# First LayerNorm's rows turned by VectorE in 32x32 blocks and placed by DMA, one period ahead, in a macaron FFN and gated delta-rule kernel

## The edit

For the first LayerNorm alone the TensorE transposes and ScalarE's copy out of PSUM are gone. ScalarE normalizes into hb with the columns in another order, VectorE transposes each 32x32 block into hx, the DMA queue of SyncE writes hx to a DRAM tile (park) and reads it back in four transfers that put each block in its place in h1T. In h1T the eight feature blocks are interleaved, so that the FFN's stationary operand is read with a step of eight elements. Statistics, rstd, normalize and the turn are done for n2 = p + 2, a period earlier than before, with one more x buffer. At the start the bias and the first x are loaded after the fourth of the eight FFN weight blocks instead of after the last, and the other weights' loads on GpSimd's queue wait for the sixth block instead of the fourth.

```diff
-XB = 6
+XB = 7
+    park = nc.dram_tensor("park", [128, C], BF16, kind="Internal").ap()
-        hT = {k: sb("hT" + k, [128, 8, 128], BF16) for k in "123"}
+        hT = {k: sb("hT" + k, [128, 8, 128], BF16)[:, :, :] for k in "23"}
+        h1T = sb("h1T", [128, C], BF16)
+        hT["1"] = h1T[:, :].rearrange("q (m c) -> q c m", c=8)
+        hx = sb("hx", [128, C], BF16)
...
 (TensorE)
-                if live(n1):
-                    e.wait_ge(s_z, upto(a))
-                    e.wait_ge(s_hb["1"], upto(n1))
-                    transposes("1", n1)
                 if live(q):
                     e.wait_ge(s_EE, 6 * q + 5)
                     e.wait_ge(s_St, 5 * q + 3)
                     p_level(q, 4)
...
-                    e.wait_ge(s_hT["1"], upto(n1))
+                    e.wait_ge(s_get, 64 * upto(n1))
                     token_major("f10", n1, hT["1"], wf, 0)
...
 (VectorE)
+            def turn_blocks(n):
+                e.wait_ge(s_hb["1"], upto(n))
+                e.wait_ge(s_put, 16 * n)
+                e.transpose(out=hx[:, :].rearrange("q (j a c) -> q j c a", j=4, c=8),
+                            in_=hb["1"][:, :].rearrange("q (j c b) -> q j c b", j=4, c=8)).then_inc(s_hx, 1)
...
+                if cb == 6:
+                    first_stats(0)
...
-                if live(n1):
-                    e.wait_ge(ldx[n1 % XB], 16 * (n1 // XB + 1))
-                    for nh in range(2):
-                        e.bn_stats(out=st["1"][:, nh * 6:(nh + 1) * 6], in_=xr[n1 % XB][:, nh * 512:(nh + 1) * 512])
-                    stats("1", n1)
+                if live(n2) and n2 >= 2:
+                    first_stats(n2)
...
                 if live(a):
                     decay_rest(a)
+                if live(n2) and n2 != 1:
+                    turn_blocks(n2)
                 if live(q):
                     attn_of(q, 0)
...
+                if n2 == 1:
+                    first_stats(1)
+                    turn_blocks(1)
...
 (ScalarE)
+            def normalize_first(n):
+                e.wait_ge(s_rs["1"], upto(n))
+                e.wait_ge(s_hx, upto(n - 1))
+                e.activation(out=hb["1"][:, :].rearrange("q (j c b) -> q c j b", j=4, c=8),
+                             in_=xr[n % XB][:, :].rearrange("q (c j b) -> q c j b", j=4, c=8), func=Act.Identity,
+                             scale=rs["1"][:, 1:2], bias=rs["1"][:, 2:3]).then_inc(s_hb["1"], 1)
...
-                if live(n1):
-                    evict_hT("1", n1)
...
 (GpSimd)
-            e.wait_ge(ldwf[3], 16)
+            e.wait_ge(ldwf[5], 16)
...
 (SyncE)
             for cb in range(8):
                 e.dma_start(out=stage[cb], in_=dr["ffn_WT"][cb * 128:(cb + 1) * 128, :]).then_inc(ldwf[cb], 16)
+                if cb == 3:
+                    load_x(0)
+                    e.dma_start(out=brow[:, :], in_=dr["ffn_b"][:, :]).then_inc(ldb, 16)
+            def put_blocks(n):
+                e.wait_ge(s_hx, upto(n))
+                e.wait_ge(s_get, 64 * n)
+                e.dma_start(out=park[:, :], in_=hx[:, :]).then_inc(s_put, 16)
+            def get_blocks(n):
+                e.wait_ge(s_put, 16 * (n + 1))
+                if n > 0:
+                    e.wait_ge(s_dfull[bank_of("f11", n - 1)], nth("f11", n - 1) + 1)
+                for j in range(4):
+                    e.dma_start(out=h1T[32 * j:32 * (j + 1), :].rearrange("b (i w) -> b i w", i=4),
+                                in_=park[:, j * 256:(j + 1) * 256].rearrange("(i b) w -> b i w", i=4)).then_inc(s_get, 16)
...
+                if live(n1) and n1 > 0:
+                    get_blocks(n1)
                 if live(a):
                     spread_taps("ckv", a, 8, 1)
                     spread_taps("cq0", a, 0, 2)
...
                 if live(a):
                     spread_taps("cq1", a, 4, 3)
+                if live(n2) and n2 > 0:
+                    put_blocks(n2)
```

More of the change, by code:

```diff
@@ L226, in build_program @@
         s_taps = {first: sem(f"s_taps{first}") for first in (8, 0, 4)}
+        s_hx, s_put, s_get = [sem(n) for n in ("s_hx", "s_put", "s_get")]
         s_x1, s_x3 = [sem(n) for n in ("s_x1", "s_x3")]
@@ L246, in live @@
             return 0 <= n < NT
-        PERIODS = range(-1, NT + 4)
+        PERIODS = range(-2, NT + 4)
         DENSE = [("kv", 0), ("q0", 0), ("wp0", -3), ("ckv", 0), ("wp1", -3), ("q1", 0), ("cq0", 0), ("f10", 1),
@@ L268, in build_program @@
         WFB = [D[0], D[1], O[0], O[1]] * 4
-        stage = [xb[:, :]] + [xr[i][:, :] for i in range(1, XB)] + [
-            dg[:, 0:2048].bitcast(F32), taps[:, :, :].rearrange("q g w -> q (g w)")[:, 0:2048].bitcast(F32)]
+        stage = [xb[:, :]] + [xr[i][:, :] for i in range(1, XB)] + [dg[:, 0:2048].bitcast(F32)]
         def rp(ap):
@@ L485, in pe_program @@
             for p in PERIODS:
-                a, n1, q, s, w = p, p + 1, p - 1, p - 2, p - 3
+                a, n1, n2, q, s, w = p, p + 1, p + 2, p - 1, p - 2, p - 3
                 if live(s):
@@ L645, in dve_program, with stats, first_stats, residual @@
                 e.drain().then_inc(s_lt, 1)
+            def stats(k, n):
+                e.drain()
+                e.wait_ge(s_rs[k], upto(n - 1))
+                e.bn_aggr(out=mv[k][:, :], in_=st[k][:, :]).then_inc(s_mv[k], 1)
+            def first_stats(n):
+                e.wait_ge(ldx[n % XB], 16 * (n // XB + 1))
+                for nh in range(2):
+                    e.bn_stats(out=st["1"][:, nh * 6:(nh + 1) * 6], in_=xr[n % XB][:, nh * 512:(nh + 1) * 512])
+                stats("1", n)
+            def turn_blocks(n):
[3 more added lines that the diff above has]
+                            in_=hb["1"][:, :].rearrange("q (j c b) -> q j c b", j=4, c=8)).then_inc(s_hx, 1)
+            def residual(kind, n, nh):
+                b = bank_of(kind, n)
+                half = slice(nh * 512, (nh + 1) * 512)
+                e.wait_ge(s_dfull[b], nth(kind, n) + 1)
+                e.tensor_tensor(out=xr[n % XB][:, half], in0=xr[n % XB][:, half], in1=D[b][:, :],
+                                op=Alu.add).then_inc(s_dfree[b], 1)
             for cb in range(8):
+                if cb == 6:
+                    first_stats(0)
                 e.wait_ge(ldwf[cb], 16)
@@ L652, in dve_program @@
                                            in1=WFB[2 * cb + nh][:, :], op0=Alu.mult, op1=Alu.add).then_inc(s_wf, 1)
[L654 to L665, removed]
             def first_residual(kind, n, nh):
@@ L795, in dve_program @@
                     s_level(q, 1)
-                if live(n1):
-                    e.wait_ge(ldx[n1 % XB], 16 * (n1 // XB + 1))
-                    for nh in range(2):
-                        e.bn_stats(out=st["1"][:, nh * 6:(nh + 1) * 6], in_=xr[n1 % XB][:, nh * 512:(nh + 1) * 512])
-                    stats("1", n1)
+                if live(n2) and n2 >= 2:
+                    first_stats(n2)
                 if p == -1:
                     e.wait_ge(ldm, 16 * 6)
+                    e.wait_ge(s_wf, 16)
                     for t in range(48):
@@ L890, in dve_program @@
                     e.wait_ge(s_tr["2"], upto(n1))
-                    e.tensor_copy(out=hT["2"][:, :, :], in_=TRb[:, :]).then_inc(s_hT["2"], 1)
+                    e.tensor_copy(out=hT["2"], in_=TRb[:, :]).then_inc(s_hT["2"], 1)
                 if live(a):
@@ L913, in evict_hT @@
                 e.wait_ge(s_tr[k], upto(n))
-                e.activation(out=hT[k][:, :, :], in_=TRb[:, :], func=Act.Copy).then_inc(s_hT[k], 1)
+                e.activation(out=hT[k], in_=TRb[:, :], func=Act.Copy).then_inc(s_hT[k], 1)
             def raw_of(kind, n, first):
@@ L987, in act_program @@
                     ee_of(q, 3)
-                if live(n1):
-                    normalize("1", n1)
+                if live(n2) and n2 != 1:
+                    normalize_first(n2)
                 if live(q):
@@ L1027, in act_program @@
                     normalize("2", n1)
+                if n2 == 1:
+                    normalize_first(1)
                 if live(a):
@@ L1042, in gp_program @@
             e.wait_ge(s_init, 1)
-            e.wait_ge(s_wf, 16)
             def rstd(k, n):
@@ L1092, in gp_program @@
                                     in1=dec[s % 2][:, :, 1:2].broadcast_to((128, 2, 64)), op=Alu.mult).then_inc(s_Sdec, 1)
-                if live(n1):
-                    rstd("1", n1)
+                if live(n2) and n2 != 1:
+                    rstd("1", n2)
                 if n1 == 0:
+                    e.wait_ge(s_wf, 16)
                     e.wait_ge(ldb, 16)
@@ L1121, in gp_program @@
                     rstd("2", n1)
+                if n2 == 1:
+                    rstd("1", 1)
                 if live(a):
@@ L1150, in sp_program, with load_x @@
                 e.dma_start(out=t_sb[:, :], in_=dr[name][:, :]).then_inc(ldc, 16)
+            def load_x(n):
```

(23 more changed lines are left out.)

## What the kernel has to compute

```python
x = x + 0.5 * ffn(layernorm(x))     # ffn(h) = h @ (W + lilora).T + b, lilora of rank 4
x = x + attn(layernorm(x))          # below
x = x + 0.5 * ffn(layernorm(x))

def attn(x):
    q, k, v = short_conv(x @ Wq.T), short_conv(x @ Wk.T), short_conv(x @ Wv.T)   # 4 taps over time
    beta = sigmoid(x @ Wbeta.T + b_beta); g = silu(x @ Wgate.T)
    gk = -exp(A_log) * softplus(x @ Wgk.T + dt_bias)
    q, k = l2norm(q), l2norm(k)
    # per step t and head: S = S*exp(gk); S += beta * k (v - k S); o = q S / 8
    return (rmsnorm(o) * rms_w * g) @ Wproj.T
```

## Where the time went without the edit

| | before |
|---|---|
| measured, median of three | 2119.22 us |
| profiled execution's own time; its span | 2119.4 us; 2117.8 us (cores 2106.4 to 2117.8) |
| busy share PE, VectorE, ScalarE, GpSimd | 95%, 69%, 52%, 63% |
| mean granted TensorE clock of the cores | 0.982 to 0.985 |
| chain that ended last | PE 88%, DMA 4%, issue 2%, SP queue 2%, VectorE 2% |
| TensorE busy from 155 to 2040 us | 1872.57 of 1885 us |
| weight load of an FFN product, mean of one | 98 ns |

### One profiled run, no edit

How to read it: one execution, slowest core, us unless ns; L and a number is a source line. 1 busy time by engine, 2 the same in 40 slices (tenths; PEclk the granted TensorE clock), 3 DMA queues, 4 the chain that set the end, 5 groups by cost and what they waited for, 6 DMA issues and landing times.

```text
span 2117.8 us, 85972 instructions; the slowest of 8 cores (2106.4 to 2117.8 us)
## 1 busy us (share of the span) xinstructions
PE 2017.9 (95%) x30996; PEld 1421.3 (67%) x30996; DVE 1467.2 (69%) x4044; ACT 1110.8 (52%) x2242; POOL 1328.9 (63%) x1748
## 2 busy tenths in 40 slices
PE   3689999999999999999999999999999999999985
PEld 0566776677777667677767767776776676666752
DVE  4357777777777777777777777777777777777753
ACT  0445555555555555555555555555555555555531
POOL 2356676667667666666766766676676666666653
PEclk9789999999999999999999999999999999999998
DMA  9322212211221221222122122112212211211210
GB/s 206 79 52 63 68 48 68 72 58 53 73 64 49 70 73 47 63 73 62 49 73 69 47 66 73 58 53 73 68 47 69 72 57 54 73 58 53 63 37 30
DMA packets 85260, 136.71 MB, mean 65 GB/s; under 512 B 16602, under 2 KB 65754, under 8 KB 84464
## 3 DMA queue, kind: packets, MB, share of 16 engines
q1 hardware_dynamic: 81888, 123.42, 20.0%
q0 software_dynamic: 2096, 7.67, 2.3%
q10 hardware_dynamic: 864, 0.13, 0.0%
HBM read 53.80 MB, written 33.55 MB: 41 GB/s over the span
## 4 chain that ended last, share of the span: by engine, by line
PE 88%; DMA 4%; issue 2%; SPq 2%; DVE 2%; ACT 1%; POOL 1%; DVEq 0%; ACTq 0%; POOLq 0%
PE D L316 30%; PE D L325 27%; PE PP L402 5%; PE D L339 5%; PE TR L346 4%; PE PP L412 2%; DMA taps<-raw 2%; PE O L445 2%; PE O L473 2%; DMA brow<-ffn_b 2%; PE SB L441 1%; SPq L1167 1%; PE O L459 1%; PE SB L453 1%; PE PP L369 1%
## 5 line engine op out<-in xcount | busy, mean ns | idle before, releaser
L316 PE MATMUL D<-wf,hT 128*128 128x512 bf16 x2048 | 489.6, 383 | 3.0 <-ACT hT L914 2.7
L909 ACT ACTIVATE hb<-xr,rs 128x1024 bf16<-128x1024 f32 x192 | 237.8, 1239 | 158.8 <-POOL rs L1054 158.5
L316 PEld LDWEIGHTS D<-wf,hT 128*128 128x128 bf16 x2048 | 186.0, 98 | 198.5 <-issue 11.0
L1048 POOL TENSOR_SCALAR rs<-mv 128x1 f32<-128x1 f32 x192 | 43.2, 225 | 395.9 <-DVE mv L658 395.7
L919 ACT ACTIVATE raw<-D 128x512 bf16<-128x512 f32 x192 | 114.7, 597 | 270.9 <-PE D L325 270.7
L325 PE MATMUL D<-hT,wq 128*128 128x128 bf16 x4096 | 255.6, 221 | 0.0
L325 PE MATMUL D<-hT,wg 128*128 128x128 bf16 x4096 | 250.9, 220 | 2.4 <-DVE gate L677 2.0
L325 PEld LDWEIGHTS D<-hT,wg 128*128 128x128 bf16 x4096 | 231.1, 98 | 31.7 <-issue 26.1
L316 PE MATMUL D<-wp,og 128*128 128x512 bf16 x1024 | 243.8, 381 | 2.6 <-DVE xr L664 0.2
L325 PEld LDWEIGHTS D<-hT,wq 128*128 128x128 bf16 x4096 | 233.7, 99 | 5.2
L664 DVE TENSOR_TENSOR xr<-xr,D 128x512 f32<-128x512 f32 x256 | 173.7, 679 | 66.0 <-PE D L316 65.8
(11 more groups left out here) (165 smaller groups left out, 4461.0 us busy)
## 6 DMA issues: line engine op xcount, KB each, us to landing
xr<-x SPq DMA_DIRECT2D x64, 512.0 KB, 3.6
out<-xr SPq DMA_DIRECT2D x64, 512.0 KB, 2.8
taps<-raw SPq DMA_DIRECT2D x384, 65.5 KB, 2.0
taps<-raw SPq DMA_DIRECT2D x384, 65.4 KB, 2.1
xr<-ffn_WT SPq DMA_DIRECT2D x5, 512.0 KB, 11.5
wq<-wqT POOLq DMA_DIRECT2D x1, 2048.0 KB, 28.7
wg<-wgT POOLq DMA_DIRECT2D x1, 2048.0 KB, 40.2
wp<-wpT POOLq DMA_DIRECT2D x8, 256.0 KB, 7.2
```

The costliest lines, as they stand in the source:

```text
L316: i = e.matmul(out=D[b][:, :], lhsT=act_T[:, cb, :], rhs=w[:, cb * C + nh * 512: cb * C + (nh + 1) * 512], start=(cb == 0), stop=(cb == 7))
L909: e.activation(out=hb[k][:, :], in_=xr[n % XB][:, :], func=Act.Identity, scale=rs[k][:, 1:2], bias=rs[k][:, 2:3]).then_inc(s_hb[k], 1)
```

## A guess before measuring

The prediction took TensorE to bound the steady part, busy 1872.57 of 1885 us. Gains of 6 to 10 us there and 2 to 5 us at the start summed to 8 to 15 us less: 2108 us, range 2084 to 2126 us.

## Timing with the edit

Change in run time: +11.8%.

The changed kernel took 2367.95 us against 2117.86 us for the kernel before: a ratio of 1.118, 95% interval 1.1158 to 1.1202. It is 250 us slower.

A forecast was written before the change was run, and what follows sets the result against it.

The forecast's parts named there:

- the term for the turn: VectorE's block transpose, steady part: nearest row a 0.69 us copy; up to twice that fits into 1.46 us of idle time.
- the removed transposes' gain: TensorE's steady periods: eight transposes hold about 0.55 us, at most 35 us over 64 periods; 6 to 10 us expected.
- the wait for VectorE: Steady period: wp1 needs the bank VectorE empties, moves up 0.1 to 0.15 us; the rest of 0.55 becomes a wait.
- a gain of 2 to 5 us from the early bias: At the start: first residual some 5 us sooner than 47.96 us, the second tile's turn and trip giving part back.
- the round trip: At the start the first residual waits for it, after weights and turn; in steady periods the DMA trip is off the path.
- The strongest case against: TensorE's stationary loads at step eight: four times slower, 392 ns, 2.5 us a period, about 2270 us; over 2% slower 0.09.
- The 0.09 on a time slower by over 2%: Whole kernel: chance given to a time over 2% slower, beside 0.88 for within 2% and 0.03 for over 2% faster.

## Review

### Why the prediction was wrong

Predicted were 2108 us, in a range of 2084 to 2126 us; measured were 2367.95 us.

**The main cause is the step of VectorE's write.** The block transpose writes 128x1024 bf16 elements with a step of eight elements, 16 bytes, and takes 4.80 us for it. The same instruction with step one takes 1.245 us, and a kernel that differs from the changed one in nothing else took 2140.12 us. So 2367.95 - 2140.12 = 228 of the 250 us hang on that step. The other 22 us are for the most part a later start (below). The turn with step one is called the dense turn here.

**The step that failed is the term for the turn.** The prediction took a dense copy of as many elements, 0.69 us, as its nearest row, allowed twice that, and found room for it in the 1.46 us for which VectorE idled at that place, so it put the turn's cost in the steady part at nothing. The turn took 4.80 us, more than three times the allowance, because the row had neither a stepped write nor a transpose in it. Of the two the step decides: at step one the turn took 1.245 us, which the allowance covers, and a plain copy from SBUF to SBUF took 2.43 us with the same step against 0.43 us dense.

**The room was there, and it made a threshold.** With only half of the columns turned, 2.51 us, the kernel took 2145.83 us. VectorE's idle time and the slack of the PSUM bank behind it hold that much. With 4.80 us VectorE added the first FFN's first half to the residual too late, and the second q convolution, which needs the PSUM bank that this addition empties, waited about 2.4 us in 60 of 64 periods, 141.2 us in all on the slowest core. Behind most of these stops the clock of TensorE was granted at half (1.2 instead of 2.4 GHz) for 3.4 or 6.8 us, and its steady mean fell from 1.00 to 0.94. With the dense turn both are gone. Set against that kernel, the slowest core lost 232 us in 59 periods: 142 at the stops and 90 in the TensorE work that follows them. That work took 19.34 us a period in most periods with the dense turn, 19.3 to 20.0 us behind the six stops after which the clock stayed full, and 20.6 to 22.2 us behind the 53 others. The prediction had neither the stop nor the clock. Why six of the stops were followed by no half clock stays open.

**Of the removed transposes' gain nothing was left.** The prediction let the wait for VectorE give back all but 0.1 to 0.15 of the 0.55 us in each period, 6 to 10 us in sum. The mechanism was right, the size too large. In the kernel with the dense turn the output projection's second half starts 2.56 us behind the state product, in the kernel before 2.57 us, and in 61 periods it shows a wait of about 0.23 us for VectorE's residual. What the prediction counted as gain is the gap from the end of that addition to the start of the product, 1002.97 - 1002.82 = 0.15 us before; with the dense turn it was still 1023.18 - 1023.04 = 0.14 us. From the first projection of the first tile to the last gate product of the last one took 2065.27 - 74.81 = 1990.46 us with the dense turn and 2046.84 - 56.41 = 1990.43 us before. The 0.55 us became a wait, all of it.

**The start had the wrong sign.** Predicted was a gain of 2 to 5 us from the early bias, with the first residual some 5 us sooner than 47.96 us. It came at 66.34 us, and the first projections started at 78.38 us instead of 56.41, some 22 us later (18.4 us later with the dense turn, at 74.81 us). The first tile's write to DRAM was issued at 34.84 us and took 18.08 us to landing, while GpSimd's 5 MB of projection weights were being loaded and the DMA engines were busy for the whole time (share 0.97 to 1.07 from 30 to 55 us); a later put took 2.0 us at the median. The prediction named the round trip but gave it no time of its own. With these loads held back until the first trip was over, the first put landed in 2.10 us, but the second, now among the weights, took 24.57 us, the first convolution started no sooner (85.95 against 85.03 us), and the kernel still took 2139.53 us. So the late start follows from the trips' place among the weight loads; an order that avoids it for both tiles was not tried.

**The strongest case against, as the prediction had it, was another one.** It feared the stationary operand read with a step of eight: loads four times as long, no longer hidden, 2270 us. These loads did rise from 98 to 146 ns in the changed kernel, which stays below the 236 ns of a product. With them in place and a dense copy instead of the turn the kernel took 2143.09 us, and with the dense turn it was as long as before from the first projection to the last gate product, so they cost next to nothing. The 0.09 on a time slower by over 2% was for these loads; the time came out slower for another reason. So the same interleaved layout was suspected on the engine where it hides, and not on the one where it doesn't.

The Trainium skill, "SBUF — State Buffer", section "Door 1: The DMA port swizzle (why `[64,N]` ≈ `[32,N]`)", says that SBUF has lines of 16 bytes, that each access which crosses to a new line pays a penalty, and that a step of 8 bf16 elements is free. The runs agree that steps cost, and differ on the rest: 1.31, 2.44 and 4.70 us for write steps of 2, 4 and 8 elements, so VectorE's write paid already for 4 elements, half a line, and most for 8. The measurement decides. The Trainium skill, "VectorE: DVE Perf Modes", section "The three transpose paths", gives 311 ns for 128x128 bf16 on VectorE, by which eight of them would be an estimated 2.5 us; the dense turn took 1.245 us here.

### What to carry to other kernels

Price an instruction by the access pattern that it will have: look for a row with the same step in the same direction, and where there is none, count the term as unknown rather than as small. A layout that saves one engine a gather puts its step on another, so ask where it hides (here under the 236 ns products) and where it doesn't. Work taken from the busiest engine pays only if nothing else fixes the distance between the instructions around it, and a DRAM round trip on the path of the first tiles must not stand behind bulk loads.

### What the runs showed of the hardware

- VectorE's write of bf16 with a step of 2 elements is almost free (1.31 against 1.25 us for 1024 columns of a block transpose), and from there the time goes nearly with the step: 2.44 us at 4 and 4.70 us at 8. A stepped read costs less: 1.97 us at 8.
- A copy of 128x1024 bf16 from SBUF to SBUF took 0.43 us dense and 2.43 us with a write step of 8, so a stepped write costs a copy still more in proportion, 5.7 times against 3.8.
- Stationary loads of 128x128 bf16 read with a step of 8 elements took 143 to 146 ns instead of 98, and hid under the products.
- On the slowest core, behind 53 of 59 stops of TensorE of about 2.4 us, one in each period, its clock was granted at half for 3.4 or 6.8 us, and the stretch of work that follows took 1.3 to 2.8 us longer than at the full clock (19.34 us).
- A write of 256 KB to DRAM took 2.0 us to landing in the steady part (median) and 18 to 25 us while 5 MB of weights were being loaded.
